# A new order of the four compute engines in a fused cross-attention and FP4 feed-forward kernel, with the first norm's apply on GpSimd

## Chip, core and metric

One core of one Trainium2 chip. The metric is the device time of one execution in microseconds; lower is better. The time before is 290.3 us, the median of 3 runs (286.28 to 292.41).

## What is computed

Per batch item (32 of them, 128 tokens by 128 features): a layer norm of x, cross-attention of the normed x over a context of 128 keys in 16 heads of 8 features with a masked softmax, a residual sum; then a second layer norm, a feed-forward of 352 hidden features whose activations and weights are rounded to FP4 in blocks of 16, and a second residual sum.

```python
x = x + _L0_xattn_ref(ctx_2048, _layernorm(x, axis=-1), L0_xattn_b, itok_Bx1_68_817)
x = x + _L0_ffn_ref(_layernorm(x, axis=-1), L0_ffn_w_gate, L0_ffn_w_up, L0_ffn_w_down)

# inside: attention
logits = jnp.einsum('bhqd,bhkd->bhqk', Q, Kh) + b
weights = jax.nn.softmax(logits + MASK_VALUE * (1.0 - valid)[:, None, None, :], axis=-1)
out = jnp.einsum('bhqk,bhkd->bhqd', weights, Vh)

# inside: feed-forward; fp4_linear rounds both operands, scale = max|block| / 6
gate = fp4_linear(x, w_gate); y = fp4_linear(x, w_up)
h = jax.nn.silu(gate) * y
return fp4_linear(h, w_down)
```

## The kernel before

All of x and the context are loaded at the start by SP's queue and stay in SBUF; results are written over x and stored two items at a time. One item is one tile of 128 rows. Each engine runs a hand-written list, `step(t)`, for t from -4 to B + 5 with B = 32; each entry of the list names the item it works on as t plus a constant, so an engine works on several items in one step. The order inside a step is the order of the program text; between engines, and between dependent instructions of one engine, semaphores are waited for (`wait(eng, semaphore, count)` does nothing for a count of 0 or less). There is one buffer each for most tiles, and `rows_ps`, `s_ps`, `st_ps`, `gate_ps` and `up_ps` in PSUM are used in turn by several steps.

The path of one item, with the names used below and the lines before:

- VectorE takes the statistics of x (bn_stats L646, bn_aggr L660). GpSimd makes slope and shift from them in four small operations that serve both norms at once (ln_var L368, ln_pow L372, ln_slope L380, ln_shift L384). ScalarE applies the first norm, **q_f** (L425). GpSimd copies q_f into q_split (L303, "q copy") and subtracts the rounded part (L327, "q subtraction"). ScalarE copies the keys into k_split, GpSimd subtracts (L339).
- TensorE transposes q_split and k_split into rows_ps (L699); ScalarE copies them out as q_rows and k_rows (L391). TensorE makes scores (L709) in two halves; VectorE takes their maxima (MAX0 L580, MAX1 L613), writes them in two parts into q_split (NM_H L624, NM_L L637); q_split is transposed again ("qm"), copied to qm_rows, and TensorE makes the transposed scores (L713), whose exponentials are taken by ScalarE (L403, L438).
- TensorE weighs the values (L725; GpSimd's "v copy" lays them out), ScalarE copies o_cols, TensorE transposes them (L795), VectorE normalizes (O_SUM L619, o_norm L630), GpSimd adds to x (x_all L360), VectorE takes the second statistics (L668, L677).
- ScalarE applies the second norm into g_in (L418). The rounding: block maximum (AMAX L538), scale (L543), inverse (L545) on VectorE, g_scaled (L334) on GpSimd, g_abs (L463) on ScalarE, g_shifted (L551) and g_grid (L553) on VectorE, gq (L319) on GpSimd. g_in also holds the hidden features of the item two before, so one rounding serves both (`H_LAG` = 2).
- TensorE transposes gq (L815), ScalarE copies gq_t (L391), then the gate (L832), up (L845) and down (L767) products, ScalarE's tanh (L469), VectorE's GATE (L688) and F_H (L588), and at last the output add (OUT L652).

`keep_busy(10)` and `keep_warm(8)` are matmuls without use, at the start and the end. The weights are rounded and transposed once, in the first steps.

Of the kernel before, what the change touches and what calls it, by code (L numbers as in the profile page):

```python
# [5 lines left out]
F32 = mybir.dt.float32  # L6
# [17 lines left out]
def cross_attention_fp4_ffn(nc, x, ctx, seq_len, key_bias, w_gate, w_up, w_down, out):  # L24
    B, S, U = x.shape
    DH = 8
# [31 lines left out]
    with ExitStack() as stack:  # L58
# [105 lines left out]
        q_act = sem("q_act")  # L164
# [45 lines left out]
        FIRST_STEP, LAST_STEP = -4, B + 5  # L210
# [67 lines left out]
        def _(pool):  # L278
# [34 lines left out]
            def step(t):  # L313
                n = t - 3
                if in_grid(n):

                    wait(pool, grid_vec[G_GRID], n + 1)
                    wait(pool, gq_turned, n)
                    nc.gpsimd.tensor_tensor(blocks(gq[:, 0:G]), blocks(g_grid[:, :]), each_block(g_scale[:, :]), ALU.mult).then_inc(gq_pool, 1)  # L319
                n = t + 3  # L320
                if here(n):

                    wait(pool, q_act, n + 1)
                    wait(pool, qm_turned, n - 2)
                    copy(q_split[:, n % 3, :, 0:2, :], times(heads(q_f[:, n % 2, :]), 2)).then_inc(q_prep[Q_H], 1)
                    wait(pool, q_prep[Q_H], n + 1)
                    nc.gpsimd.tensor_tensor(q_split[:, n % 3, :, 2, :], heads(q_f[:, n % 2, :]), q_split[:, n % 3, :, 0, :].bitcast(F32),  # L327
                                            ALU.subtract).then_inc(q_prep[Q_L], 1)
                n = t - 2
                if in_grid(n):  # L330

                    wait(pool, grid_vec[G_INV], n + 1)
                    wait(pool, grid_vec[G_SHIFTED], n)
                    nc.gpsimd.tensor_tensor(blocks(g_scaled[:, :]), blocks(g_in[:, :]), each_block(g_inv[:, :]), ALU.mult).then_inc(grid_vec[G_SCALED], 1)  # L334
                n = t + 2
                if here(n):

                    wait(pool, k_high, n + 1)
                    nc.gpsimd.tensor_tensor(k_split[:, n % 2, :, 1, :], heads(kv_all[:, n, 0:U]), k_split[:, n % 2, :, 0, :].bitcast(F32),  # L339
                                            ALU.subtract).then_inc(k_low, 1)  # L340
                n = t
# [9 lines left out]
                if t == 1:  # L351

                    pool.wait_ge(w_vec[G_GRID], 1)
                    nc.gpsimd.tensor_tensor(blocks(w_raw[:, :]), blocks(w_grid[:, :]), each_block(w_scale[:, :]),
                                            ALU.mult).then_inc(w_pool, 1)
                n = t - 1
                if here(n):

                    wait(pool, res_vec[O_NORM], n + 1)
                    nc.gpsimd.tensor_tensor(x_all[:, n, :], o_norm[:, :], x_all[:, n, :], ALU.add).then_inc(res_vec[O_RES], 1)  # L360
                n = t + 4
                if in_norms(n):
# [26 lines left out]
        def _(act):  # L389
# [7 lines left out]
            def step(t):  # L397
                n = t - 1
                if here(n):

                    wait(act, st_done[1], n + 1)
                    wait(act, pv_done, n - 1)
                    nc.scalar.activation(probs[:, n % 2, 1], st_ps[:, :, :, :].rearrange("p e i q -> p (e i) q"), ACT.Exp).then_inc(exp_done[1], 1)  # L403
                n = t
# [5 lines left out]
                n = t - 2  # L410
                if here(n):

                    wait(act, shift_pool, n + LN_LAG + 1)
                    wait(act, grid_vec[G_SCALED], n)
                    wait(act, res_vec[O_RES], n + 1)
                    if n == 0:
                        act.wait_ge(vec_const, VEC_CONSTANTS)
                    nc.scalar.activation(g_in[:, 0:U], x_all[:, n, :], ACT.Identity, bias=ln_shift[:, LN2:LN2 + 1],  # L418
                                         scale=ln_slope[:, 0, LN2:LN2 + 1]).then_inc(xn_act, 1)
                n = t + 3  # L420
                if here(n):
# [5 lines left out]
                n = t - 1  # L427
                if here(n):

                    wait(act, pv_done, n + 1)  # L430
                    wait(act, o_turned, n)
                    copy(o_cols[:, :], o_ps[:, 0, :]).then_inc(o_kept, 1)
                n = t
                if here(n):

                    wait(act, st_done[0], n + 1)
                    wait(act, pv_done, n - 1)
                    nc.scalar.activation(probs[:, n % 2, 0], st_ps[:, :, :, :].rearrange("p e i q -> p (e i) q"), ACT.Exp).then_inc(exp_done[0], 1)  # L438
                if t == 2:

                    act.wait_ge(w_turned, 2)
                    copy(w_gate_t[:, :], gate_ps[:, 0:IP]).then_inc(w_kept, 1)
                    copy(w_up_t[:, :], up_ps[:, 0:IP]).then_inc(w_kept, 1)
                    act.wait_ge(w_turned, 3)
                    copy(w_down_t[:, :, :].rearrange("p c n -> p (c n)"), gate_ps[:, 0:IP]).then_inc(w_kept, 1)
                n = t - 3
                if in_grid(n):

                    wait(act, gq_turned, n + 1)
                    wait(act, up_done, upto(n))  # L450
                    wait(act, down_done, upto(n - H_LAG))
                    copy(gq_t[:, :, :].rearrange("p c s -> p (c s)"), gq_ps).then_inc(gq_kept, 1)
                n = t + 2
                if here(n):

                    wait(act, q_turned, n + 1)
                    wait(act, scores_done[1], n - 1)
                    copy(q_rows[:, n % 2], rows_ps[:, :, :]).then_inc(q_kept, 1)
                n = t - 2
# [4 lines left out]
                n = t - 3  # L464
                if here(n):

                    wait(act, gate_done, n + 1)
                    wait(act, ffn_vec[F_GATE], n)
                    nc.scalar.activation(th[:, :], gate_ps[:, 0:I], ACT.Tanh, scale=0.5).then_inc(tanh_done, 1)  # L469
                n = t + 2  # L470
                if here(n):

                    wait(act, k_turned, n + 1)
                    wait(act, st_done[1], n - 2)
                    copy(k_rows[:, n % 3], rows_ps[:, :, :]).then_inc(k_kept, 1)
                if t == 0:

                    act.wait_ge(w_vec[G_SCALED], 1)
                    nc.scalar.activation(w_abs[:, :], w_scaled[:, :], ACT.Abs, scale=ROUND_FACTOR).then_inc(w_abs_done, 1)
                n = t + 3  # L480
                if here(n):
# [11 lines left out]
                    copy(k_split[:, n % 2, :, 3, 0:2], bm_parts[:, n, :].bitcast(F32).unsqueeze(1).broadcast_to((P, H, 2))).then_inc(k_bias, 1)  # L493

# [3 lines left out]
        def _(dve):  # L498
# [75 lines left out]
            def step(t):  # L574
                n = t + 1
# [5 lines left out]
                n = t - 4  # L581
# [7 lines left out]
                if t == -2:  # L589
                    dve.wait_ge(w_loaded, 16 * 5)  # L590
                    w_step(G_AMAX, G_SCALE, G_INV)
                n = t - 2
                if in_grid(n):
# [5 lines left out]
                    wait(dve, grid_vec[G_SCALED], n)  # L599
                    grid(n, G_AMAX)  # L600
                n = t - 2
                if in_grid(n):

                    grid(n, G_SCALE)
                n = t - 2
                if in_grid(n):

                    grid(n, G_INV)
                n = t + 1
                if here(n):  # L610

# [266 lines left out]
```

## Time and profile before

| | |
|---|---|
| median of 3 runs | 290.3 us (286.28 to 292.41) |
| the profiled execution | 288.42 us, its span 286.6 us |
| mean granted clock of TensorE | 0.994 of full speed |
| TensorE matmul busy | 249.5 us (87% of the span) |
| VectorE busy | 241.6 us (84%) |
| ScalarE busy | 218.0 us (76%) |
| GpSimd busy | 193.4 us (67%) |

The span runs from the first to the last instruction of the profiled execution. In the rows, PE is TensorE's matmul, PEld its weight load, DVE VectorE, ACT ScalarE, POOL GpSimd, SPq SyncE's queue. A number in square brackets behind a timeline row is idle time ahead of the instruction and who ended it. Matmuls are pipelined and their ends are modelled, so a busy TensorE is not one at its peak. Idle time of an engine that doesn't set the pace costs nothing.

### The profile page before, as it was taken

To read this page: it belongs to the slowest core of one execution; us is meant where nothing else is said; L and a number is where in the kernel's file an instruction comes from. 1 tells how busy PE (TensorE), PEld (TensorE's weight loads), DVE (VectorE), ACT (ScalarE), POOL (GpSimd) and SP (SyncE) were. 2 spreads that over 40 slices of the span, in tenths; PEclk is the share of its full clock that TensorE was granted. 3 is DMA by queue.
4 is the path that set the end of the run, shared out by engine and by line. 5 is a ranking of instruction groups with operands and counts; after the bars stand their busy time and mean duration, and the time that the engine had idled before them with its cause. 6 is when DMAs were issued, how large, how long until landed. Compare 5 with 4: busy or idle time off the path is not lost. (4 is left out here: it accounts for less than half of the span.)

```text
span 286.6 us, 9314 instructions
## 1 busy us (share of the span) xinstructions
PE 249.5 (87%) x3291; PEld 194.5 (68%) x3291; DVE 241.6 (84%) x608; ACT 218.0 (76%) x426; POOL 193.4 (67%) x400
## 2 busy tenths in 40 slices
PE   0699786889999999999999999999999999876985
PEld 0598674667777776777777777777777777655775
DVE  5454577999999999999999999999999999867551
ACT  2415678999999998999999999999999998773230
POOL 5613556777777777777777777777777776665331
PEclk9999999999999999999999999999999999999799
DMA  4996000000000000000000000000000000000000
GB/s 123 317 327 192 2 3 1 2 2 0 3 22 3 18 2 22 2 19 2 22 3 18 2 23 2 21 1 22 3 21 0 21 3 22 0 22 0 22 18 21
DMA packets 11582, 9.55 MB, mean 33 GB/s; under 512 B 720, under 2 KB 10768, under 8 KB 11536
## 3 DMA queue, kind: packets, MB, share of 16 engines
q1 hardware_dynamic: 11536, 8.95, 10.5%
q8 instruction: 27, 0.44, 0.7%
q14 instruction: 19, 0.16, 0.2%
HBM read 6.85 MB, written 2.10 MB: 31 GB/s over the span
## 5 line engine op out<-in xcount | busy, mean ns | idle before, releaser
L709 PEld LDWEIGHTS s_ps<-k_rows,q_rows 26*128 26x128 f32 x512 | 34.5, 190 | 24.0 <-ACT k_rows L391 15.6
L699 PE MATMUL rows_ps<-ident_f,q_split 128*128 128x128 f32 x256 | 41.0, 284 | 8.6 <-POOL q_split L327 8.6
L368 POOL TENSOR_TENSOR ln_var<-ln_mv,eps 128x2 f32<-128x2 f32 x37 | 17.3, 468 | 43.4 <-DVE ln_mv L677 36.0
L709 PE MATMUL s_ps<-k_rows,q_rows 26*128 26x128 f32 x512 | 43.5, 288 | 3.1 <-DVE neg_max L580 1.5
L580 DVE TENSOR_REDUCE neg_max<-s_ps 128x8 f32<-128x1024 f32 x32 | 39.0, 1219 | 7.7 <-PE s_ps L709 7.7
L403 ACT ACTIVATE probs<-st_ps 128x1024 f32<-128x1024 f32 x32 | 32.7, 1023 | 13.8 <-PE st_ps L713 13.8
L713 PE MATMUL st_ps<-qm_rows,k_rows 28*128 28x128 f32 x512 | 42.4, 283 | 0.0
L334 POOL TENSOR_TENSOR g_scaled<-g_in,g_inv 128x480 f32<-128x480 f32 x34 | 34.1, 1004 | 11.3 <-DVE g_inv L545 9.4
L613 DVE TENSOR_REDUCE neg_max<-s_ps 128x8 f32<-128x1024 f32 x32 | 37.3, 1167 | 4.2 <-PE s_ps L709 4.2
L438 ACT ACTIVATE probs<-st_ps 128x1024 f32<-128x1024 f32 x32 | 32.8, 1026 | 9.0 <-PE st_ps L713 9.0
L832 PE MATMUL gate_ps<-w_gate_t,gq_t 128*128 128x352 f32 x64 | 27.7, 514 | 13.6 <-ACT gq_t L391 13.6
L319 POOL TENSOR_TENSOR gq<-g_grid,g_scale 128x480 f32<-128x480 bf16 x34 | 34.1, 1004 | 6.3 <-DVE g_grid L553 6.3
L725 PE MATMUL o_ps<-probs,v_pad 128*32 128x128 f32 x1024 | 34.6, 276 | 2.6 <-ACT probs L403 2.5
L699 PEld LDWEIGHTS rows_ps<-ident_f,q_split 128*128 128x128 f32 x256 | 28.9, 143 | 10.7 <-issue 8.6
L713 PEld LDWEIGHTS st_ps<-qm_rows,k_rows 28*128 28x128 f32 x512 | 33.5, 185 | 1.2 <-issue 1.2
L725 PEld LDWEIGHTS o_ps<-probs,v_pad 128*32 128x32 f32 x1024 | 26.0, 109 | 7.0 <-ACT probs L403 3.9
L391 ACT ACTIVATE gq_t<-gate_ps 128x512 f32<-128x512 f32 x34 | 20.2, 593 | 12.3 <-PE gate_ps L815 12.3
L372 POOL TENSOR_TENSOR ln_pow<-ln_var,half_neg 128x2 f32<-128x2 f32 x37 | 26.0, 702 | 2.9
L538 DVE TENSOR_REDUCE g_inv<-g_in 128x30 f32<-128x480 f32 x34 | 22.2, 653 | 6.3 <-ACT g_in L418 3.3
L767 PE MATMUL up_ps<-w_down_t,gq_t 128*128 128x128 f32 x192 | 27.5, 280 | 0.0
L845 PE MATMUL up_ps<-w_up_t,gq_t 128*128 128x352 f32 x64 | 26.6, 498 | 0.3
L551 DVE SCALAR_TENSOR_TENSOR g_shifted<-g_abs,g_scaled 128x480 f32<-128x480 bf16 x34 | 21.9, 644 | 5.6 <-ACT g_abs L463 5.6
(94 smaller groups left out, 593.7 us busy)
## 6 DMA issues: line engine op xcount, KB each, us to landing
kv_all<-in_ctx_dram SPq DMA_DIRECT2D x1, 3072.0 KB, 21.0
out_dram<-x_all SPq DMA_DIRECT2D x16, 128.0 KB, 1.8
kv_all<-in_ctx_dram SPq DMA_DIRECT2D x1, 768.0 KB, 7.2
x_all<-in_x_dram SPq DMA_DIRECT2D x1, 384.0 KB, 5.3
kv_all<-in_ctx_dram SPq DMA_DIRECT2D x1, 256.0 KB, 3.6
w_raw<-in_L_ffn_w_down_dram SPq DMA_DIRECT2D x1, 176.0 KB, 4.1
x_all<-in_x_dram SPq DMA_DIRECT2D x1, 128.0 KB, 2.2
w_raw<-in_L_ffn_w_gate_dram SPq DMA_DIRECT2D x1, 128.0 KB, 3.3
```

The costliest lines, as they stand in the source:

```text
L319: nc.gpsimd.tensor_tensor(blocks(gq[:, 0:G]), blocks(g_grid[:, :]), each_block(g_scale[:, :]), ALU.mult).then_inc(gq_pool, 1)
L334: nc.gpsimd.tensor_tensor(blocks(g_scaled[:, :]), blocks(g_in[:, :]), each_block(g_inv[:, :]), ALU.mult).then_inc(grid_vec[G_SCALED], 1)
L403: nc.scalar.activation(probs[:, n % 2, 1], st_ps[:, :, :, :].rearrange("p e i q -> p (e i) q"), ACT.Exp).then_inc(exp_done[1], 1)
L438: nc.scalar.activation(probs[:, n % 2, 0], st_ps[:, :, :, :].rearrange("p e i q -> p (e i) q"), ACT.Exp).then_inc(exp_done[0], 1)
L580: nc.vector.tensor_reduce(neg_max[:, 0:HC], scores, AX_X, ALU.max, negate=True).then_inc(max_vec[MAX0], 1)
L613: nc.vector.tensor_reduce(neg_max[:, HC:H], scores, AX_X, ALU.max, negate=True).then_inc(max_vec[MAX1], 1)
L699: last = nc.tensor.transpose(rows_ps[:, i, :], src[:, 4 * i:4 * i + 4].rearrange("p h s d -> p (h s d)").bitcast(F32), ident_f[:, :])
L709: last_s = nc.tensor.matmul(s_ps[:, e, i, :], q_rows[at, n % 2, i, :], k_rows[at, n % 3, i, :], start=True, stop=True)
L713: last_t = nc.tensor.matmul(st_ps[:, e, i, :], k_rows[at, m % 3, i, :], qm_rows[at, i, :], start=True, stop=True)
L725: last = nc.tensor.matmul(o_ps[32 * i:32 * i + 32, 0, c * P:(c + 1) * P], v_pad[:, p, i, 64 * e + 32 * c:64 * e + 32 * c + 32], probs[:, p ...
L767: last = nc.tensor.matmul(down_ps, gq_t[:, 1 + c, :], w_down_t[:, c, :], start=(c == 0), stop=(c == IC - 1))
L832: nc.tensor.matmul(gate_ps[:, 0:I], gq_t[:, 0, :], w_gate_t[:, 0:I], start=True, stop=True).then_inc(gate_done, 1)
```

## The change

The four lists are put in another order, and entries get other constants. What is computed stays, and every instruction but one stays on its engine with its operands: q_f moves from ScalarE's ACTIVATE (scale and bias per row) to a GpSimd `tensor_scalar` with the same two per-row values, and its semaphore q_act becomes q_pool. Steps run from -5 to B + 9. The orders, as item relative to each engine's own t:

- **VectorE before:** MAX0 +1, F_H -4, AMAX -2, scale -2, inverse -2, MAX1 +1, O_SUM -1, NM_H +1, o_norm -1, NM_L +1, bn_stats +4, OUT -6, bn_aggr +4, second bn_stats -1, g_shifted -2, second bn_aggr -1, g_grid -2, GATE -3.
- **VectorE after:** MAX0 +2, second bn_stats -1, bn_aggr +4, OUT -6, second bn_aggr -1, GATE -3, g_shifted -2, bn_stats +5, g_grid -2, MAX1 +2, F_H -3, NM_H +2, O_SUM 0, AMAX -1, o_norm 0, scale -1, NM_L +2, inverse -1.
- **GpSimd before:** gq -3, q copy +3, q subtraction +3, g_scaled -2, k subtraction +2, v copy 0, x_all -1, the four of the norms +4.
- **GpSimd after:** q_f +4, q copy +4, v copy +2, q subtraction +4, x_all 0, g_scaled -1, k subtraction +4, the four of the norms +5, gq -1.
- **ScalarE before:** second exponential -1, qm_rows 0, g_in -2, q_f +3, o_cols -1, first exponential 0, gq_t -3, q_rows +2, g_abs -2, tanh -3, k_rows +2, k_split +3.
- **ScalarE after:** tanh -6, qm_rows -2, g_abs -5, k_split +1, o_cols -3, q_rows 0, first exponential -2, g_in -4, k_rows 0, gq_t -5, second exponential -2.
- **TensorE before:** scores +1 with transposed scores -1, qm 0, down -6, weigh -1, scores +1 with transposed scores 0, o -1, gq -3, q +2, gate -3, k +2, up -3.
- **TensorE after:** up -6, down -8, k 0, o -3, gq -5, scores 0 with transposed scores -2, gate -5, qm -1, weigh -2, q +1, scores 0 with transposed scores -1.

Some waits come with it: g_abs for the g_grid of the item before, MAX1 for NM_L, down for F_H, and at the first and last four items some of TensorE's transposes for the copies before them. The useless matmuls at the start are the same in number; those at the end are four groups of 8 in each of the last 8 steps instead of in each of the last 5. The core of the diff:

```diff
-        FIRST_STEP, LAST_STEP = -4, B + 5
+        FIRST_STEP, LAST_STEP = -5, B + 9
...
@@ gpsimd, step @@
+                n = t + 4
+                if here(n):
+
+                    wait(pool, shift_pool, n + 1)
+                    wait(pool, q_prep[Q_L], n - 1)
+                    nc.gpsimd.tensor_scalar(q_f[:, n % 2, :], x_all[:, n, :], ln_slope[:, 0, LN1:LN1 + 1], ln_shift[:, LN1:LN1 + 1],
+                                            ALU.mult, ALU.add).then_inc(q_pool, 1)
...
                     wait(pool, ln_pool[POW_ROOT], n + 1)
-                    wait(pool, q_act, min(n, B))
+                    wait(pool, q_pool, min(n, B))
...
@@ scalar, step @@
-                n = t + 3
-                if here(n):
-
-                    wait(act, shift_pool, n + 1)
-                    wait(act, q_prep[Q_L], n - 1)
-                    nc.scalar.activation(q_f[:, n % 2, :], x_all[:, n, :], ACT.Identity, bias=ln_shift[:, LN1:LN1 + 1],
-                                         scale=ln_slope[:, 0, LN1:LN1 + 1]).then_inc(q_act, 1)
...
                     wait(act, grid_vec[G_SCALED], n + 1)
+                    wait(act, grid_vec[G_GRID], n)
                     nc.scalar.activation(g_abs[:, :], g_scaled[:, :], ACT.Abs, scale=ROUND_FACTOR).then_inc(grid_abs, 1)
...
@@ tensor, step @@
-                if t >= B + 1:
+                if t >= B + 2:
                     keep_warm(8)
```

## Rows read from the trace of the kernel before

**Rows 1.** Timeline of VectorE, one step: start us, duration us, engine, line, operation, tile

```profile
149.07 1.22 DVE L580 TENSOR_REDUCE neg_max<-s_ps 128x8 f32<-128x1024 f32 x1
150.21 0.51 DVE L588 SCALAR_TENSOR_TENSOR g_in<-gated,up_ps 128x352 f32<-128x352 f32 x1
150.81 0.65 DVE L538 TENSOR_REDUCE g_inv<-g_in 128x30 f32<-128x480 f32 x1
151.50 0.18 DVE L543 TENSOR_SCALAR g_scale<-g_inv 128x30 f32<-128x30 f32 x1
151.72 0.34 DVE L545 RECIPROCAL g_inv<-g_scale 128x30 f32<-128x30 f32 x1
151.98 1.16 DVE L613 TENSOR_REDUCE neg_max<-s_ps 128x8 f32<-128x1024 f32 x1
...
154.56 0.64 DVE L551 SCALAR_TENSOR_TENSOR g_shifted<-g_abs,g_scaled 128x480 f32<-128x480 bf16 x1
...
155.24 0.66 DVE L553 SCALAR_TENSOR_TENSOR g_grid<-g_abs,g_shifted 128x480 bf16<-128x480 bf16 x1
155.82 0.52 DVE L688 SCALAR_TENSOR_TENSOR gated<-th,gate_ps 128x352 f32<-128x352 f32 x1
156.25 1.22 DVE L580 TENSOR_REDUCE neg_max<-s_ps 128x8 f32<-128x1024 f32 x1
```

**Rows 2.** Windows: stretch, length, busy us per engine (x instructions), PEclk, DMA share, GB/s

```profile
56.00:242.00 186.00, 174.43 (x2377) 132.54 (x2378) 180.54 (x462) 168.87 (x335) 143.20 (x283) 1.00 0.04 11
```

**Rows 3.** Timeline of TensorE, one step, columns as in rows 1

```profile
158.91 0.60 PE L815 MATMUL gate_ps<-ident_f,gq 128*128 128x128 f32 x4
...
160.35 0.86 PE L832 MATMUL gate_ps<-w_gate_t,gq_t 128*128 128x352 f32 x2 [0.40 <-ACT gq_t L391]
161.04 0.60 PE L699 MATMUL rows_ps<-ident_f,k_split 128*128 128x128 f32 x4
...
162.35 0.32 PE L709 MATMUL s_ps<-k_rows,q_rows 26*128 26x128 f32 x1
```

**Rows 4.** Waits, 56 to 242 us: total us, times, longest us

```profile
POOL ln_var L368 <- DVE ln_mv L677: 29.0, 26, 1.1
PEld gate_ps L832 <- ACT gq_t L391: 16.5, 26, 0.6
```

**Rows 5.** Timeline of GpSimd, the step of rows 1

```profile
152.14 1.00 POOL L334 TENSOR_TENSOR g_scaled<-g_in,g_inv 128x480 f32<-128x480 f32 x1
...
155.44 0.51 POOL L368 TENSOR_TENSOR ln_var<-ln_mv,eps 128x2 f32<-128x2 f32 x1 [1.12 <-DVE ln_mv L677]
156.03 0.70 POOL L372 TENSOR_TENSOR ln_pow<-ln_var,half_neg 128x2 f32<-128x2 f32 x1
...
157.24 1.00 POOL L319 TENSOR_TENSOR gq<-g_grid,g_scale 128x480 f32<-128x480 bf16 x1
```

**Rows 6.** Lines of ScalarE, whole span: busy us, mean ns, then idle before

```profile
L463 ACT ACTIVATE g_abs<-g_scaled 128x480 bf16<-128x480 f32 x34 | 20.8, 613 | 3.4 <-POOL g_scaled L334 3.1
...
L425 ACT ACTIVATE q_f<-x_all,ln_shift,ln_slope 128x128 f32<-128x128 f32 x32 | 15.4, 482 | 6.8 <-POOL ln_shift L384 6.8
```

**Rows 7.** Lines of GpSimd, 56 to 242 us

```profile
L334 POOL TENSOR_TENSOR g_scaled<-g_in,g_inv 128x480 f32<-128x480 f32 x26 | 26.1, 1005 | 3.5 <-DVE g_inv L545 1.6
...
L360 POOL TENSOR_TENSOR x_all<-o_norm,x_all 128x128 f32<-128x128 f32 x26 | 11.9, 457 | 1.1
...
L303 POOL TENSOR_SCALAR q_split<-q_f 128x256 fp32r<-128x256 f32 x25 | 10.1, 405 | 1.2
L303 POOL TENSOR_SCALAR v_pad<-kv_all 128x128 f32<-128x128 f32 x26 | 7.8, 298 | 0.0
```

**Rows 8.** Timeline of the end, TensorE and SP's queue

```profile
283.63 1.95 PE L738 MATMUL s_ps<-ident_b 128*128 128x128 bf16 x32
...
284.15 0.37 SPq L271 DMA_DIRECT2D out_dram<-x_all  x1
```

**Rows 9.** Timeline of GpSimd near the start

```profile
8.42 0.19 POOL L368 TENSOR_TENSOR ln_var<-ln_mv,eps 128x2 f32<-128x2 f32 x1
```

More of the change, by code:

```diff
@@ L409, in step @@
                     copy(qm_rows[:, :, :], rows_ps[:, :, :]).then_inc(qm_kept, 1)
[L410 to L419, printed above, removed]
@@ L433, in step @@
[L433 to L445, printed above, removed]
@@ L446, in step @@
[L446 to L458, printed above, removed]
@@ L470, in step @@
[L470 to L480, printed above, removed]
+                n = t + 1
                 if here(n):
@@ new lines, in step @@
+                if n == 0:
+                    masks()
+                n = t - 6
+                if here(n):
+                    wait(dve, down_done, n + 1)
+                    wait(dve, up_done, upto(n + H_LAG + 1))
+                    nc.vector.tensor_tensor(x_all[:, n, :], down_ps, x_all[:, n, :], ALU.add).then_inc(out_vec, 1)
+                n = t - 1
+                if here(n):
+                    wait(dve, res_vec[LN2_STATS], n + 1)
+                    wait(dve, shift_pool, n + LN_LAG)
+                    nc.vector.bn_aggr(ln_mv[:, LN2, :], ln2_stats[:, :]).then_inc(res_vec[LN2_AGGR], 1)
@@ L740, in step @@
             def step(t):
-                n, m = t + 1, t - 1
+                n = t - 6
+                if here(n):
+                    wait(pe, ffn_vec[F_H], n)
+                    wait(pe, out_vec, n - H_LAG)
+                    wait(pe, gq_kept, n + 1)
+                    nc.tensor.matmul(up_ps[:, 0:I], gq_t[:, 0, :], w_up_t[:, 0:I], start=True, stop=True).then_inc(up_done, 1)
+                if t >= B + 2:
+                    keep_warm(8)
+                n = t - 8
+                if here(n):
+                    wait(pe, gq_kept, n + H_LAG + 1)
+                    wait(pe, out_vec, n)
+                    wait(pe, ffn_vec[F_H], upto(n + 2))
+                    for c in range(IC):
+                        last = nc.tensor.matmul(down_ps, gq_t[:, 1 + c, :], w_down_t[:, c, :], start=(c == 0), stop=(c == IC - 1))
+                    last.then_inc(down_done, 1)
@@ new lines, in step @@
+                if in_grid(n):
+                    wait(pe, gq_pool, n + 1)
+                    wait(pe, ffn_vec[F_GATE], upto(n))
+                    if n == 0:
+                        pe.wait_ge(w_kept, 3)
+                    for c in range(1 + IC):
+                        last = nc.tensor.transpose(gq_ps[:, c * P:(c + 1) * P], gq[:, c * P:(c + 1) * P], ident_f[:, :])
+                    last.then_inc(gq_turned, 1)
+                if t >= B + 2:
+                    keep_warm(8)
+                n, m = t, t - 2
@@ L750, in step @@
                 scores_and_turned(n, m, 0)
-                if -1 <= t < 2:
+                if 0 <= t < 3:
                     keep_busy(10)
-                n = t
+                n = t - 5
+                if here(n):
+                    wait(pe, gq_kept, n + 1)
+                    nc.tensor.matmul(gate_ps[:, 0:I], gq_t[:, 0, :], w_gate_t[:, 0:I], start=True, stop=True).then_inc(gate_done, 1)
+                n = t - 1
                 if here(n):
@@ L833, in step @@
-                n = t + 2
-                if here(n):
-                    wait(pe, k_low, n + 1)
-                    wait(pe, k_bias, n + 1)
-                    wait(pe, q_kept, n + 1)
-                    turn(k_split[:, n % 2], k_turned)
-                n = t - 3
-                if here(n):
-                    wait(pe, ffn_vec[F_H], n)
-                    wait(pe, out_vec, n - H_LAG)
-                    nc.tensor.matmul(up_ps[:, 0:I], gq_t[:, 0, :], w_up_t[:, 0:I], start=True, stop=True).then_inc(up_done, 1)
```

358 lines of the change are left out of this document (193 added, 165 removed).

## The prediction

> **What bounds the kernel now.** I read the windows by stage first, then VectorE's timeline over one step, the waits, GpSimd and TensorE around the same step, and the end. Between 56 and 242 us the kernel repeats one step 26 times: the first maximum L580 comes back after 156.25 - 149.07 = 7.18 us [rows 1], and 186 us / 26 = 7.15 agrees [rows 2]. That stretch is two thirds of the span. In it VectorE is busy 180.54 of 186 us, ScalarE 168.87, GpSimd 143.20 [rows 2]. TensorE's 174.43 counts overlapping matmuls; it waits for ScalarE's gq_t copy at each step (0.40 us before the gate matmul [rows 3], 16.5 us in 26 steps at its weight loads [rows 4]). GpSimd idles 1.12 us a step before ln_var [rows 4, 5]. VectorE waits for nobody in those rows: its 18 instructions follow each other, so its own chain sets the 7.18 us, and what the other engines save is worth nothing until VectorE's chain gets shorter.
>
> It has slack of one kind. Instructions that don't need each other overlap a little: L688 lasts 0.52 and its successor starts 0.43 us after it; L580 lasts 1.22 and the next starts 1.14 after it [rows 1]. Where the next instruction reads what the one just before it wrote, it starts late: L588 to L538 takes 0.60 for the same 128x352 size as L688's 0.43; L538 to L543 takes 0.69 for 0.65 of work; L543 to L545 0.22 for 0.18 [rows 1].
>
> **VectorE's new order.** It puts one unrelated instruction into each of these gaps: the copy of the maxima and the sum's reciprocal between F_H (L588) and the block maximum (L538), o_norm between L538 and L543, the low part of the maxima between L543 and L545. Gains: 0.60 - 0.43 = 0.17; 0.69 - (0.65 - 0.08) = 0.12; 0.22 - (0.18 - 0.08) = 0.12; together 0.41 us. The pair L551 and L553 keeps one instruction between (0.68 from start to start now [rows 1]), and L668 and L677 get two, so no new neighbours depend on each other. VectorE alone would need 7.18 - 0.41 = 6.77 us a step.
>
> The Trainium skill, VectorE: DVE Perf Modes, section The DRAIN you can't avoid, says that chained operations cost the same with a semaphore after each as with one at the end. By that rule the 0.41 us would be nothing and the step stay 7.18. The same-size pair 0.60 against 0.43 speaks against it here, so the sum goes by the row; the rule's case is a rival below.
>
> **ScalarE** loses q_f, 0.482 us [rows 6]. It has idle time, so this alone is worth nothing; it gives the new order room. Its g_abs gets one more wait, for the g_grid of the item before, which is a step old by then; behind it stand the k_split copies, q_rows and the exponentials, and nobody waits longer for those.
>
> **GpSimd** takes q_f. The trace has no GpSimd operation with two scalars from memory. Nearest rows: the copy of the same 128x128 with two constants, 0.298; the broadcast copy to 256, 0.405; the subtraction with two tensor inputs 128x128, about L360's 0.457; the 480-wide product, 1.005 [rows 7]. Lower end 0.30, upper end 1.0; it is by shape nearest to the first, and two loads of a scalar come on top, so I take 0.40. The copy to q_split now stands right behind it and waits for it (0.08, the handoff from L545's end at 152.06 to L334 at 152.14 [rows 1, 5]), and the subtraction that stood right behind that copy now has the v copy between, which gives about as much back. GpSimd's own sum: 7.18 - 1.12 = 6.06, plus 0.40 = 6.46 us, under 6.77.
>
> Its waits are for shift_pool and for a q subtraction two items back, both earlier in GpSimd's own queue. Behind q_f in that queue stand the q_split copies, the v copy, x_all's sum and g_scaled; the last two are what VectorE waits for. The tightest circle I find runs through both engines: g_grid, gq, q_f, q copy, v copy, q subtraction, x_all, g_scaled, ScalarE's g_abs, g_shifted, g_grid. Its work: 1.005 twice (gq has g_scaled's size) + 0.40 + 0.405 + 0.298 + 0.457 twice (the q subtraction has x_all's size) [rows 7] + 0.613 [rows 6] + 0.64 + 0.66 [rows 1] = 5.94 us, four handoffs at 0.08, and 0.1 for the bn_stats between g_shifted and g_grid (an estimate): 6.4 us. That leaves 0.4 to 6.77.
>
> **TensorE.** The gq transposes and the gate matmul are 160.35 - 158.91 = 1.44 us apart, the k transposes and the scores that read k_rows 162.35 - 161.04 = 1.31 [rows 3]; ScalarE's copy lies in each. In the new order the o and gq transposes stand behind the k transposes, and the scores between gq and gate, so both copies are covered but for 0.1 to 0.3 us (an estimate: the two spans less the work that now stands in them). TensorE's need is at most 7.18 - 0.40 = 6.78, less where the second wait shrinks too. By my addition along the new order its scores have to start about 1.1 us before the maximum that reads them, for tanh, g_abs and the o transposes to come in time; nothing in the new waits holds it back by more than the gq product, so I expect it to get there. If it doesn't, VectorE waits at GATE or g_shifted.
>
> **How much per step.** Three engines and a circle end between 6.4 and 6.8. I take 6.85: VectorE's 6.77 plus 0.08 for waits that the fits leave. Gain 0.33 us over 27 steps (the 26 and one's worth of half-full ones) = 8.9 us.
>
> **Start and end.** The labels run from -5 to B + 9 instead of -4 to B + 5, but that is mostly another count. By the code an item's output add comes 7 steps after its first maximum, in the twelfth of 18 places; it will come 8 steps after, in the fourth. Taken as about 0.7 and 0.2 of a step (an estimate) that is 7.7 x 7.18 = 55 and 8.2 x 6.77 = 56 us: as deep as before. In the first steps each link waits for the one before; the new order changes which, and I cost the start at nothing, within 2 us either way. No transfer moves on SP's queue: the loads come first as before, stores follow out_vec. At the end 32 warming matmuls follow the last down product, 1.95 us, and run beside the last add and the store from 284.15, whose end makes the span's 286.6 [rows 8]. By the new code it is 88 (24 more in the step of the last down product, 32 in each of two steps behind it), at 0.061 us 5.4 us: 283.63 + 5.4 = 289.0, or 2.4 us past the old end. They hide behind nothing, so I add 2.4.
>
> Sum: 288.42 (the profiled execution, 286.6 span and 1.8 around it) - 8.9 + 2.4 = 281.9 us. The median of the runs, 290.3, is 0.65% over that execution; the same ratio would make 283.7.
>
> **The rivals.**
> The pairs cost nothing: a reduction or a reciprocal starts late whatever stands before it, or another engine ends where VectorE did. Step 7.1 to 7.18; 288.42 - 0.08 x 27 + 2.4 = 288.7 to 288.42 + 2.4 = 290.8 us. For it: VectorE's idle time is only 5.5 of 186 us [rows 2], so half of what I gain is overlap, not idle time. Against it: 0.60 and 0.43 us for one size. The rule of VectorE: DVE Perf Modes in the Trainium skill, told above, comes out here.
>
> q_f is dear. The circle has 7.18 - 6.4 = 0.78 to give before the old step is reached, so at 1.0 us the step is 6.4 + 0.6 = 7.0 and the gain falls to 0.18 x 27 = 4.9: 288.42 - 4.9 + 2.4 = 285.9 us. From about 1.2 us on it decides the other way; no row for 128 elements is near that.
>
> Slower: the four norm operations behind g_grid. In GpSimd's new order they stand directly before gq, and ln_var waits for L677, which VectorE now does just before g_shifted and g_grid. When alone ln_var takes 0.19 us [rows 9]; in the steady step it takes 0.51 and ends at 155.95, when L553 ends (155.24 + 0.66 = 155.90) [rows 1, 5]: it seems held by VectorE's operation on two tensors. If the rest are held so, gq starts late and everything behind it in the circle. From 155.44 to gq's start it takes 1.8 us now [rows 5]. If 0.78 us of it lies behind g_grid the step is 7.18; if pow, slope and shift all do (157.24 - 156.03 = 1.21), 6.4 + 1.2 = 7.6, and 288.42 + 0.42 x 27 + 2.4 = 302 us. Against it: ln_var would start about 0.3 us before g_shifted, so pow, whose inputs are two columns, is under way by then, and I expect 0.1 to 0.35 us behind g_grid: step 6.5 to 6.75, under VectorE's.
> The Trainium skill, SBUF — State Buffer, section Who interferes with whom, says that a VectorE instruction with two SBUF inputs contends with a GpSimd instruction that reads SBUF. The stretched ln_var agrees with it.
>
> **How the numbers follow.** 2% of 288.4 is 5.8 us, about what a measurement of this kernel can tell from no change; the line is 282.6. The forecast, steps of 6.7 to 7.0 us and 276 to 286 us (288.42 - 0.48 x 27 + 2.4 = 277.9 and 288.42 - 0.18 x 27 + 2.4 = 285.9, with the start's 2 us), gets 0.62; its middle lies just under the line, and a shorter start or a part of the warming that is hidden would help, so 0.45 of it counts as faster and 0.17 as the same. The pairs for nothing get 0.14, the same. The dear q_f gets 0.08, half same, half slower. The held norms, or TensorE that doesn't get ahead, get 0.16, a quarter of it the same. Faster 0.45, same 0.39, slower 0.16. For 8 in 10 the range reaches from 275 (step 6.65, a shorter start) through the no-gain cases to 292.
>
> **What the profile will show.** Right: the first maximum comes back after 6.8 to 6.9 us; L538, L543 and L545 start under 0.02 us of idle time; q_f on GpSimd lasts 0.3 to 0.5; ln_var idles under 0.8 us a step; TensorE's wait for gq_t falls under 0.3. Wrong: VectorE waits for g_abs, tanh or the o transposes at every step (TensorE not ahead, or gq late); gq starts more than 0.5 us after g_grid's end (norms held); q_f over 0.8; or the step is short and the start or the end grew by more than 4 us. The last useless matmuls should end about 5 us after the last down product starts its copy out; if the store still ends last, the 2.4 us are wrong.

## The result, and the profile after

The changed kernel takes 275.3 us (median of 4 runs, 273.14 to 277.71) against 289.3 (286.28 to 292.41) before: ratio 0.952, 95% interval 0.940 to 0.965. The ratio leaves out one slow execution of each kernel (292.41 and 277.71, each more than 1.5% above its kernel's fastest), and the profile after is of the slow one. The forecast was 281.9 with a range from 275 to 292: the median lies 0.3 us above the lower end, and the fastest execution, 273.14, below it. The profiled execution took 277.71 us, 10.7 less than the 288.42 of before.

The page, busy time and the granted clock in 40 slices of 6.9 us:

```profile
PE 253.8 (92%) x3387; PEld 202.3 (73%) x3387; DVE 231.8 (84%) x608; ACT 204.3 (74%) x394; POOL 210.8 (76%) x432
...
PEclk9999995799999999999999999999999999999999
```

The stretch of 26 nearly equal steps, from the first maximum at 53.46 us to the one at 228.29 (columns as in [rows 2]); the same maxima stood at 55.35 and 242.41 before:

```profile
53.46:228.29 174.83, 173.39 (x2381) 135.28 (x2382) 171.31 (x462) 158.37 (x311) 156.07 (x307) 1.00 0.04 11
```

174.83 us stand where 187.06 did: 12.2 us saved, 6.72 us a step where it was 7.19. The start is 1.9 us shorter (55.35 to 53.46). From the last of these maxima to the end it takes 275.7 - 228.29 = 47.4 us where it took 286.6 - 242.41 = 44.2: 3.2 longer. Together -12.2 - 1.9 + 3.2 = -10.9 of the span.

VectorE's step (answers [rows 1]):

```profile
140.89 1.16 DVE L590 TENSOR_REDUCE neg_max<-s_ps 128x8 f32<-128x1024 f32 x1
...
142.51 0.49 DVE L624 SCALAR_TENSOR_TENSOR gated<-th,gate_ps 128x352 f32<-128x352 f32 x1
142.92 0.66 DVE L561 SCALAR_TENSOR_TENSOR g_shifted<-g_abs,g_scaled 128x480 f32<-128x480 bf16 x1
143.50 0.29 DVE L634 BATCH_NORM_STATS2 ln_stats<-x_all 128x6 f32<-128x128 f32 x1
143.70 0.64 DVE L563 SCALAR_TENSOR_TENSOR g_grid<-g_abs,g_shifted 128x480 bf16<-128x480 bf16 x1
144.26 1.22 DVE L643 TENSOR_REDUCE neg_max<-s_ps 128x8 f32<-128x1024 f32 x1
145.60 0.52 DVE L651 SCALAR_TENSOR_TENSOR g_in<-gated,up_ps 128x352 f32<-128x352 f32 x1
146.04 0.17 DVE L656 CAST q_split<-neg_max 128x16 fp32r<-128x16 f32 x1
146.11 0.25 DVE L662 RECIPROCAL o_inv<-o_ps 128x16 f32<-128x16 f32 x1
146.28 0.60 DVE L548 TENSOR_REDUCE g_inv<-g_in 128x30 f32<-128x480 f32 x1
146.79 0.28 DVE L684 TENSOR_TENSOR o_norm<-o_ps,o_inv 128x128 f32<-128x128 f32 x1
146.99 0.34 DVE L553 TENSOR_SCALAR g_scale<-g_inv 128x30 f32<-128x30 f32 x1
147.24 0.17 DVE L695 TENSOR_TENSOR q_split<-neg_max,q_split 128x16 fp32r<-128x16 f32 x1
147.36 0.34 DVE L555 RECIPROCAL g_inv<-g_scale 128x30 f32<-128x30 f32 x1
147.62 1.16 DVE L590 TENSOR_REDUCE neg_max<-s_ps 128x8 f32<-128x1024 f32 x1
```

The maximum comes back after 147.62 - 140.89 = 6.73 us. Read the starts, not the durations: F_H (L651) to its successor 0.44, the block maximum (L548) to its successor 0.51. F_H itself starts 1.34 us after the second maximum (L643), where a successor that has nothing to wait for starts 1.14 later, as in [rows 1]: 0.2 us of wait. VectorE's own need is thus 6.73 - 0.2 = 6.53 us.

GpSimd's step (answers [rows 5]):

```profile
142.74 0.20 POOL L367 TENSOR_TENSOR ln_var<-ln_mv,eps 128x2 f32<-128x2 f32 x1 [0.26 <-DVE ln_mv L618]
143.01 1.13 POOL L373 TENSOR_TENSOR ln_pow<-ln_var,half_neg 128x2 f32<-128x2 f32 x1
...
144.66 1.01 POOL L400 TENSOR_TENSOR gq<-g_grid,g_scale 128x480 f32<-128x480 bf16 x1
145.65 0.45 POOL L319 TENSOR_SCALAR q_f<-x_all,ln_slope,ln_shift 128x128 f32<-128x128 f32 x1
...
146.83 0.46 POOL L341 TENSOR_TENSOR q_split<-q_f,q_split 128x128 fp32r<-128x128 f32 x1
```

q_f takes 0.45. gq starts at 144.66, 0.32 after g_grid's end (143.70 + 0.64).

TensorE, with ScalarE's copy of the keys (answers [rows 3]), and the waits from 56 to 224 us (answers [rows 4]):

```profile
145.23 0.60 PE L710 MATMUL rows_ps<-ident_f,k_split 128*128 128x128 f32 x4
...
145.88 0.60 PE L809 MATMUL gate_ps<-ident_f,gq 128*128 128x128 f32 x4
146.52 0.32 PE L720 MATMUL s_ps<-k_rows,q_rows 26*128 26x128 f32 x1
...
147.17 0.86 PE L829 MATMUL gate_ps<-w_gate_t,gq_t 128*128 128x352 f32 x2
```

```profile
145.87 0.60 ACT L407 ACTIVATE k_rows<-rows_ps 128x512 fp32r<-128x512 f32 x1 [0.44 <-PE rows_ps L710]
```

```profile
PEld s_ps L720 <- ACT k_rows L407: 6.3, 24, 0.3
...
POOL ln_var L367 <- DVE ln_mv L618: 5.6, 22, 0.3
...
PEld gate_ps L829 <- ACT gq_t L407: 0.7, 3, 0.2
```

The wait for gq_t has gone (16.5 us at the weight loads before, 0.7 now). Half of the wait for k_rows is left: 145.87 + 0.60 = 146.47, and the scores start at 146.52; at the weight loads it is 6.3 us in 24 steps, 0.26 each. Before, from 56 to 242 us, it was 0.52 each:

```profile
PEld s_ps L709 <- ACT k_rows L391: 13.4, 26, 0.7
```

The end (answers [rows 8]):

```profile
270.37 5.08 PE L749 MATMUL s_ps<-ident_b 128*128 128x128 bf16 x88
```

```profile
270.57 0.29 DVE L612 TENSOR_TENSOR x_all<-up_ps,x_all 128x128 f32<-128x128 f32 x1 [3.69 <-PE up_ps L768]
```

The useless matmuls end at 275.45, 4.6 us after the last add.

### The profile page after: what moved, and what is told of

Same layout as the page of the kernel before. It is cut to its first block, busy times and chain, and to the rows that moved or that the text cites. A ratio compares the mean times of both kernels' runs of the same rounds, so it can differ in the third digit from the quotient of the medians.

```text
span 275.7 us, 9592 instructions
## 1 busy us (share of the span) xinstructions
PE 253.8 (92%) x3387; PEld 202.3 (73%) x3387; DVE 231.8 (84%) x608; ACT 204.3 (74%) x394; POOL 210.8 (76%) x432
## 3 DMA queue, kind: packets, MB, share of 16 engines
HBM read 6.85 MB, written 2.10 MB: 32 GB/s over the span
## 4 chain that ended last, share of the span: by engine, by line
DVE 42%; issue 25%; PE 17%; POOL 12%; DMA 1%; ACT 1%; DVEq 1%; POOLq 1%; SPq 0%
DVE neg_max L643 10%; DVE g_grid L563 5%; DVE g_shifted L561 5%; PE rows_ps L710 4%; PE up_ps L744 4%; DVE gated L624 3%; POOL gq L400 3%; POOL g_scaled L353 3%; PE s_ps L720 2%; DVE o_norm L684 2%; DVE ln_stats L596 2%; PE s_ps L749 2%; DVE g_scale L553 2%; POOL ln_pow L373 2%; PE o_ps L736 2%
## 5 line engine op out<-in xcount | busy, mean ns | idle before, releaser
L710 PE MATMUL rows_ps<-ident_f,q_split 128*128 128x128 f32 x256 | 42.1, 289 | 7.4 <-POOL q_split L341 4.1
L643 DVE TENSOR_REDUCE neg_max<-s_ps 128x8 f32<-128x1024 f32 x32 | 39.0, 1219 | 9.2 <-PE s_ps L720 9.2
L710 PEld LDWEIGHTS rows_ps<-ident_f,q_split 128*128 128x128 f32 x256 | 30.3, 146 | 21.4 <-issue 10.3
L724 PE MATMUL st_ps<-qm_rows,k_rows 28*128 28x128 f32 x512 | 43.0, 286 | 0.0
L373 POOL TENSOR_TENSOR ln_pow<-ln_var,half_neg 128x2 f32<-128x2 f32 x37 | 35.8, 968 | 3.0 <-POOL ln_var L367 0.2
L736 PE MATMUL o_ps<-probs,v_pad 128*32 128x128 f32 x1024 | 35.4, 280 | 0.2 <-ACT probs L503 0.2
L736 PEld LDWEIGHTS o_ps<-probs,v_pad 128*32 128x32 f32 x1024 | 26.6, 111 | 6.1 <-ACT probs L503 5.2
L768 PEld LDWEIGHTS up_ps<-w_down_t,gq_t 128*128 128x128 f32 x192 | 26.0, 191 | 5.5
L407 ACT ACTIVATE k_rows<-rows_ps 128x512 fp32r<-128x512 f32 x32 | 19.1, 596 | 13.9 <-PE rows_ps L710 13.8
L758 PE MATMUL up_ps<-w_up_t,gq_t 128*128 128x352 f32 x64 | 27.4, 509 | 0.1
L809 PE MATMUL gate_ps<-ident_f,gq 128*128 128x128 f32 x136 | 20.9, 276 | 6.3 <-POOL gq L400 5.6
```

Of the source, the lines that this page charges most:

```text
L407: return nc.scalar.activation(o, i, ACT.Copy)
L643: nc.vector.tensor_reduce(neg_max[:, HC:H], scores, AX_X, ALU.max, negate=True).then_inc(max_vec[MAX1], 1)
L710: last = nc.tensor.transpose(rows_ps[:, i, :], src[:, 4 * i:4 * i + 4].rearrange("p h s d -> p (h s d)").bitcast(F32), ident_f[:, :])
L724: last_t = nc.tensor.matmul(st_ps[:, e, i, :], k_rows[at, m % 3, i, :], qm_rows[at, i, :], start=True, stop=True)
L736: last = nc.tensor.matmul(o_ps[32 * i:32 * i + 32, 0, c * P:(c + 1) * P], v_pad[:, p, i, 64 * e + 32 * c:64 * e + 32 * c + 32], probs[:, p ...
L768: last = nc.tensor.matmul(down_ps, gq_t[:, 1 + c, :], w_down_t[:, c, :], start=(c == 0), stop=(c == IC - 1))
```

## The experiments

A step is given as the mean of the last 15 intervals between first maxima, from VectorE's timeline, single longer ones included; it is 7.18 us before and 6.72 after. The kernel before had a median of 292.2 us (285.96 to 292.5) beside pairs_back, before_filled, before_qf_pool and after_qf_act, of 286.9 (285.95 to 290.0) beside one_pair, two_pairs and qf_twice, and of 288.5 (286.44 to 292.27) beside the other four.

### Do dependent neighbours cost time?

**pairs_back**: the new kernel with the dependent pairs of the old order.

```diff
 MAX1
-F_H, NM_H, O_SUM, AMAX, o_norm, scale, NM_L, inverse
+NM_H, O_SUM, F_H, AMAX, scale, inverse, o_norm, NM_L
 MAX0
```

> The changed kernel with one thing undone on VectorE: F_H, block maximum, scale and inverse stand directly behind one another again (the copy of the maxima and O_SUM go in front of F_H, o_norm and NM_L behind the inverse). Its step is 6.73 us in the changed kernel, of which VectorE works about 6.5 and waits 0.2 ahead of F_H. Theory (dependent neighbours cost 0.17 + 0.12 + 0.12 us): VectorE needs 6.5 + 0.41 = 6.9 to 7.0 us and waits for nobody; the step is 6.9 to 7.0, the time 5 to 8 us over the changed kernel's 275. Rival (the pairs cost nothing, another engine's new order made the gain): step stays 6.73, time within 2 us of the changed kernel.

293.7 us, step 7.35. In the right direction but 0.4 us too long, because the order makes more than the three pairs: NM_H now reads what MAX1 just wrote and starts 1.25 us after it, O_SUM starts 0.28 us after that copy (0.07 in the new kernel), and NM_L comes so late that TensorE waits for it (16.5 us in 21 steps). Too much moved at once to price the pairs, so two narrower kernels followed.

**one_pair**: only F_H and the block maximum are neighbours.

```diff
-F_H, NM_H, O_SUM, AMAX, o_norm, scale, NM_L, inverse
+F_H, AMAX, NM_H, O_SUM, scale, o_norm, NM_L, inverse
```

> The new kernel with one dependent pair put back on VectorE: the block maximum stands right behind F_H, which writes what it reads; every other dependent pair keeps at least one instruction between. Theory (a dependent neighbour starts late): F_H to block maximum is 0.60 to 0.62 us from start to start, where F_H to the copy of the maxima is 0.44 in the new kernel; VectorE needs 6.53 + 0.17 = 6.70 us, still under TensorE's 6.73, so the step stays 6.73 to 6.77 and F_H starts earlier behind the second maximum (1.15 to 1.25 us instead of 1.34). Rival (the reduction itself is late, whatever stands before it, or pairs cost nothing): 0.43 to 0.45 us from start to start, step 6.73, F_H at 1.34.

281.9 us (ratio 0.984, 0.967 to 1.001), step 6.86. VectorE's timeline:

```profile
141.40 1.22 DVE L643 TENSOR_REDUCE neg_max<-s_ps 128x8 f32<-128x1024 f32 x1
142.54 0.51 DVE L651 SCALAR_TENSOR_TENSOR g_in<-gated,up_ps 128x352 f32<-128x352 f32 x1
143.14 0.65 DVE L548 TENSOR_REDUCE g_inv<-g_in 128x30 f32<-128x480 f32 x1
143.71 0.32 DVE L672 CAST q_split<-neg_max 128x16 fp32r<-128x16 f32 x1
143.93 0.24 DVE L678 RECIPROCAL o_inv<-o_ps 128x16 f32<-128x16 f32 x1
```

The pair costs what was said: 143.14 - 142.54 = 0.60 from start to start against 0.44. F_H starts 1.14 behind the maximum, so VectorE waits for nobody here. The step is longer than the expected 6.73 to 6.77 for another reason: the copy of the maxima (L672) takes 0.32 instead of 0.17, and the next instruction starts 0.22 instead of 0.07 after it. Pair and copy are 0.16 + 0.15 on 6.53 = 6.84. What lengthens the copy stands in the last section.

**two_pairs**: block maximum, scale and inverse in a row, no other dependent neighbours.

```diff
-NM_H, O_SUM, AMAX, o_norm, scale, NM_L, inverse
+NM_H, O_SUM, NM_L, o_norm, AMAX, scale, inverse
```

> The new kernel with block maximum, scale and inverse in a row on VectorE, and no other dependent neighbours. Theory (a dependent neighbour starts late): block maximum to scale 0.69 and scale to inverse 0.21 us from start to start, 0.24 us more of VectorE's time, 6.77 us a step, and F_H as early as it can be (1.14 to 1.2 us behind the second maximum): the step is 6.77 to 6.85. Rival (pairs cost nothing): block maximum to scale 0.52 and scale to inverse 0.10 us, step 6.73.

VectorE's timeline:

```profile
142.88 0.64 DVE L548 TENSOR_REDUCE g_inv<-g_in 128x30 f32<-128x480 f32 x1
143.56 0.18 DVE L553 TENSOR_SCALAR g_scale<-g_inv 128x30 f32<-128x30 f32 x1
143.77 0.34 DVE L555 RECIPROCAL g_inv<-g_scale 128x30 f32<-128x30 f32 x1
```

0.68 and 0.21 from start to start, as expected of a dependent neighbour that starts late; the rival, that pairs cost nothing, had 0.52 and 0.10 and is out. The step bears this out less: its mean is 6.81, but two of the fifteen are 7.11 and 7.24, for a reason that was not followed, and the others 6.70 to 6.76, under the 6.77 that was the least expected and hardly over the changed kernel's 6.72. The time, 275.2 us, can't be told from the changed kernel's.

### Do the parts help the old order alone?

**before_filled**: the old kernel with three independent instructions moved into VectorE's gaps.

```diff
-F_H, AMAX, scale, inverse, ..., NM_L, bn_stats, OUT, bn_aggr, second bn_stats
+F_H, bn_stats, AMAX, OUT, scale, bn_aggr, inverse, ..., NM_L, second bn_stats
```

> The kernel before with VectorE's list alone changed: bn_stats of the first norm goes between F_H and the block maximum, the output add between block maximum and scale, bn_aggr between scale and inverse. Theory (VectorE's dependent neighbours set the step): VectorE needs 7.18 - 0.41 = 6.77; step 6.8 to 7.0, as TensorE and ScalarE keep their old lists and then wait for each other, time 280 to 285 us. Rival (the old lists of the other engines end at the same place): step 7.1 to 7.2, time 286 to 290. Second rival (the moved output add and statistics make VectorE wait for TensorE): step over 7.2.

291.1 us (287.73 to 293.06), step 7.26: no gain. The gaps are filled (F_H to its successor 0.43 us), but the second bn_stats now waits, as VectorE's timeline has it:

```profile
153.94 0.29 DVE L668 BATCH_NORM_STATS2 ln_stats<-x_all 128x6 f32<-128x128 f32 x1 [0.47 <-POOL x_all L360]
```

The three fillers had stood between o_norm and the second statistics and covered the way through GpSimd's x_all and back. The gap went from one place to another. The new order fills the gaps and avoids this, since its second statistics are those of the item before the one that it normalizes (-1 against 0).

**before_qf_pool**: the old kernel with q_f on GpSimd, right before the q copy.

```diff
+nc.gpsimd.tensor_scalar(q_f[:, n % 2, :], x_all[:, n, :], ln_slope[...], ln_shift[...], ALU.mult, ALU.add)
...
-nc.scalar.activation(q_f[:, n % 2, :], x_all[:, n, :], ACT.Identity, bias=ln_shift[...], scale=ln_slope[...])
```

> The kernel before with q_f alone moved: ScalarE's operation becomes GpSimd's two-scalar operation directly ahead of the q copy, all lists otherwise as they were. Theory (VectorE sets the step, GpSimd has 1.12 us of idle time): q_f lasts 0.45 us, GpSimd's wait ahead of ln_var falls to about 0.6 us, step stays 7.15 to 7.2, time within 1% of before. Rival (GpSimd's queue is on the circle through g_scaled already): step 7.4 to 7.6, time 295 to 300.

295.9 us, step 7.44: slower by 0.26, as the rival had it. GpSimd's and VectorE's timelines:

```profile
145.88 0.51 POOL L372 TENSOR_TENSOR ln_var<-ln_mv,eps 128x2 f32<-128x2 f32 x1 [1.12 <-DVE ln_mv L674]
```

```profile
144.79 0.30 DVE L665 BATCH_NORM_STATS2 ln_stats<-x_all 128x6 f32<-128x128 f32 x1 [0.19 <-POOL x_all L364]
```

0.45 us more work, and the idle time before ln_var is still the 1.12 of [rows 5]. It was no room: x_all releases VectorE's second bn_stats (L665 here), which stands ahead of g_shifted and of the second aggregate, and this aggregate releases ln_var. What is put before x_all moves all of it.

### Does q_f, or GpSimd, set the new step?

**after_qf_act**: the new kernel with q_f back on ScalarE.

```diff
-nc.gpsimd.tensor_scalar(q_f[:, n % 2, :], ...)
...
+nc.scalar.activation(q_f[:, n % 2, :], ...)
```

> The changed kernel with q_f back on ScalarE, directly behind g_in, ahead of k_rows, where ScalarE idles 0.44 us a step. Theory (TensorE's circle through k_rows sets the step of 6.73; GpSimd's place for q_f is only one that has room): step 6.7 to 6.85, time within 1% of the changed kernel. Rival 1 (GpSimd's circle sets it): GpSimd is 0.45 us shorter and the step falls to 6.5 to 6.6. Rival 2 (ScalarE has no room): k_rows comes late, step 7.0 or more, time 282 and over.

276.0 us, step 6.73, as the theory of TensorE's list had it: the step neither falls to 6.5 (GpSimd's circle) nor grows to 7.0 (no room on ScalarE).

**qf_twice**: the new kernel with q_f computed twice, the first time into a tile that nobody reads.

```diff
+nc.gpsimd.tensor_scalar(q_spare[:, n % 2, :], x_all[:, n, :], ...)
 nc.gpsimd.tensor_scalar(q_f[:, n % 2, :], x_all[:, n, :], ...)
```

> The new kernel with q_f computed twice on GpSimd, the first time into a spare tile that nobody reads. The place where a dear q_f would have been felt: GpSimd idles 0.26 us of 6.73 before ln_var, and a second q_f adds about 0.45 less 0.08 of overlap = 0.37. Theory (GpSimd's room is only that idle time, because its other waits are already closed): step 6.84 to 6.95. Rival (the circle through GpSimd and VectorE has more room, as ln_pow is no longer held once it starts later): step 6.73 to 6.78.

275.5 us, step 6.73: the rival was right. GpSimd's and VectorE's timelines:

```profile
139.52 0.19 POOL L370 TENSOR_TENSOR ln_var<-ln_mv,eps 128x2 f32<-128x2 f32 x1
139.79 0.70 POOL L376 TENSOR_TENSOR ln_pow<-ln_var,half_neg 128x2 f32<-128x2 f32 x1
```

```profile
139.81 0.68 DVE L564 SCALAR_TENSOR_TENSOR g_shifted<-g_abs,g_scaled 128x480 f32<-128x480 bf16 x1
```

The idle time before ln_var is gone and ln_pow takes 0.70 where it took 1.13: it starts 0.02 us before g_shifted here, 0.09 after it in the changed kernel. 0.26 + 0.43 is more than the second q_f. Where q_f stands, and even what it costs up to the double, is worth nothing in the new order.

### What sets the 6.73?

**warm_before_s0** and **warm_before_s1**: three useless matmuls a step on TensorE, before the first half of the scores (where it waits for k_rows) or before the second half (where it doesn't).

```diff
 n, m = t, t - 2
+if 4 <= n < B:
+    wait(pe, max_vec[MAX1], n)
+    keep_warm(3)
...
 n, m = t, t - 1
+if n >= 4: keep_warm(3)
```

> The changed kernel with three useless 128x128 bf16 matmuls (about 0.18 us) a step on TensorE for items 4 to 31, between the gq transposes and the first scores, where TensorE waits 0.2 us for ScalarE's k_rows copy. Theory (the step of 6.73 us is TensorE's circle: its matmuls, and the wait for k_rows behind the k transposes): they lie in that wait; step 6.73 to 6.8. Rival (VectorE sets the step, TensorE has room everywhere): step 6.73, and the same for the next run too.

> The same three matmuls a step, but between the q transposes and the second scores, where TensorE waits for nobody. Theory (TensorE's circle sets the step): step 6.73 + 0.18 = 6.9 to 6.95, span 5 to 6 us longer than the changed kernel's. Rival (VectorE sets it): step stays 6.73 as long as 0.2 us of room are there.

277.7 us and a step of 6.73 in the first; 282.2 us and 6.89 in the second, where VectorE's wait at F_H grows (waits from 70 to 225 us). Each is one execution, so the steps are compared and not the times; the granted clock of the steady stretch is 1.00 in both.

```profile
DVE g_in L651 <- PE up_ps L768: 6.3, 22, 0.6
```

F_H starts 1.46 us after the second maximum here (148.33 - 146.87), 1.34 in the changed kernel. The same work costs nothing in the k_rows wait and 0.16 us outside it: TensorE's list, with the 0.26 us that it waits for k_rows, sets the new step, and VectorE follows.

**k_before_down**: the k transposes before the down product, so that it covers the k_rows copy.

```diff
-up, down, k, o, gq
+up, k, down, o, gq
```

> The changed kernel with TensorE's k transposes ahead of the down product instead of behind it, so that k_rows is copied while down runs. The wait for k_rows (0.2 us) goes; but F_H waits for down, which ends 0.44 us later. Theory A (TensorE's circle alone sets the step): 6.5 to 6.6, time 269 to 271. Theory B (a second circle, down, F_H, g_grid, gq, gq transposes, lies just under it): F_H waits 0.5 us or more, the step stays 6.7 to 6.8, time 275 to 277.

276.43 and 280.73 us, step 6.85 (6.94 and 6.70 in turn), against 6.5 to 6.6 by theory A and 6.7 to 6.8 by theory B. Down ends later, and F_H needs it (waits from 70 to 225 us):

```profile
DVE g_in L651 <- PE up_ps L780: 7.8, 22, 0.8
```

That is 0.35 a step, less than the 0.5 of theory B, but of its kind: one wait was exchanged for another. No order tried was shorter than 6.72.

### The end

**no_trailing_warm**: the new kernel without the useless matmuls behind the last down product (the cut shows three of the four groups; the one ahead of the down product runs up to B + 7).

```diff
-if t >= B + 2:
+if B + 2 <= t <= B + 6:
     keep_warm(8)
```

> The changed kernel without the useless matmuls behind the last down product (88 of them, 5.1 us). Theory (they run 2.2 us past the store and end the span): span 2 to 2.5 us shorter, 273 us against 275.3, step as before. Rival (the store or the end of the program comes as late anyway): no difference.

273.6 us (ratio 0.944, 0.931 to 0.956), the lowest time here. Its last add:

```profile
269.35 0.29 DVE L612 TENSOR_TENSOR x_all<-up_ps,x_all 128x128 f32<-128x128 f32 x1 [3.69 <-PE up_ps L768]
```

The span ends at 271.9, 271.9 - 269.64 = 2.3 us behind this add, and 275.7 - 270.86 = 4.8 behind it in the changed kernel: the matmuls cost 2.6 us (4.84 less 2.26). The two ratios' intervals overlap, so by the ratios alone the two versions aren't told apart. At equal mean granted clock the times come near the 2.6: 270.75 against 273.14 at 0.994, 273.32 against 275.25 and 275.41 at 0.981.

## Why the prediction was right, and where not

**The direction and its main mechanism held.** Dependent neighbours cost 0.13 to 0.17 us from start to start: F_H 0.60 against 0.44 (one_pair), the block maximum 0.68 against 0.51 (two_pairs), the scale 0.21 (two_pairs) against 0.08 in after_qf_act, where nothing holds it. The Trainium skill, VectorE: DVE Perf Modes, section The DRAIN you can't avoid, has chained operations cost the same with a semaphore after each as with one at the end. For a reader that stands right behind its writer the measured 0.60 against 0.44 for the same F_H decides. Every reader here also waits for its writer's semaphore, so whether the data or the wait makes it late is not separated.

**VectorE's 6.77 was mis-sized; it needs 6.53.** Start to start, before and after: F_H 0.60 to 0.44 (said: 0.17 less), block maximum 0.69 to 0.51 (said 0.12 less, is 0.18), scale 0.22 to 0.25 (said 0.12 less; GpSimd's q subtraction took it back, see below). Together 0.31 of the 0.41. Not foreseen: the copy of the maxima, 0.29 us to its successor before and 0.07 after, 0.22 less; and the four statistics, the output add and g_shifted, 1.44 us before (from the start of bn_stats L646 at 153.80 to g_grid at 155.24) and 1.32 after, 0.12 less, a part of it the handoff from x_all at which L668 started late. 7.18 - 0.31 - 0.22 - 0.12 = 6.53.

**"VectorE waits for nobody in those rows: its own chain sets the 7.18 us" was too simple**, and so was GpSimd's sum, which took the 1.12 us before ln_var off as free. before_qf_pool and before_filled show a second circle (a chain of waits that comes back to its own start one step later) as long as VectorE's, through x_all, the second statistics, the rounding and back. That the forecast still came out on the right side rests on the new order opening this circle too; the prediction had no term for that, and here it was lucky. GpSimd's x_all and the second bn_stats that reads it, before and after:

```profile
153.87 0.46 POOL L360 TENSOR_TENSOR x_all<-o_norm,x_all 128x128 f32<-128x128 f32 x1
154.35 0.29 DVE L668 BATCH_NORM_STATS2 ln_stats<-x_all 128x6 f32<-128x128 f32 x1
```

```profile
147.25 0.49 POOL L347 TENSOR_TENSOR x_all<-o_norm,x_all 128x128 f32<-128x128 f32 x1
148.70 0.28 DVE L596 BATCH_NORM_STATS2 ln_stats<-x_all 128x6 f32<-128x128 f32 x1
```

Before, bn_stats starts 0.02 us after x_all's end; in the new order it has 0.96 us of room.

**The step was said to be 6.85 from VectorE; it is 6.72 and TensorE's.** The prediction had TensorE's need as "at most 6.78" with 0.1 to 0.3 us of a copy uncovered: 6.72 and 0.26. Its wait for gq_t fell under 0.3, as said, and VectorE waits for g_abs in one step (0.5 us) and never for tanh, so TensorE got ahead. How much of this the new lists of TensorE and ScalarE bring by themselves is read from the waits only; no run put them back alone. The first maximum comes back a little earlier than the 6.8 to 6.9 that were to be seen.

**GpSimd**: q_f 0.45 (said 0.40), gq 0.32 behind g_grid (said 0.1 to 0.35), ln_var's idle time 0.26 (said under 0.8). That pow would be "under way by then" was wrong: it starts 0.09 after g_shifted and is held. The rival of a dear q_f had no ground: the circle stood a doubled one.

**Start and end**: the start was costed at nothing within 2 us and is 1.9 shorter in the profile, but that holds by luck, since the granted clock fell there. Between the fifth and the sixth first maximum (42.47 to 53.46 us) it is 0.60 on average, and the stretch takes 10.99 us; the same stretch takes 8.29 in qf_twice and 8.21 in k_before_down, at a granted clock of 1.00. The sixth maximum stands at 49.97 and 49.33 us in those two, over 5 us ahead of the 55.35 of before: without the fall the new start is mis-sized by more than its 2 us. What shortens it was not tested. The trailing matmuls were put at 2.4 us and cost 2.6; the rest of the end grew by 0.6.

The profiled execution lies 4.2 us under the forecast (the median 6.6): 12.2 instead of 8.9 from the steps is 3.3, the start 1.9, the end 0.8 the other way, and 0.2 lies around the span.

## What to carry to other kernels

Read VectorE's timeline from start to start: in this kernel a reader right behind its writer starts 0.13 to 0.17 us later than an unrelated instruction would, and a neighbour is free only if nothing was covered by it at its old place. Idle time of another engine is room only if nothing that it waits for depends on its own work of the same step; adding a known piece of work there shows it. When one engine's list gets shorter, look which engine's list is next (here TensorE's, 0.45 us below), since the rest of the gain ends there.

## What was not expected of the hardware

A small copy or scale on VectorE that starts while a GpSimd operation runs is held until that ends. In the kernel before, GpSimd and VectorE:

```profile
153.10 0.45 POOL L339 TENSOR_TENSOR k_split<-kv_all,k_split 128x128 fp32r<-128x128 f32 x1
```

```profile
153.21 0.38 DVE L624 CAST q_split<-neg_max 128x16 fp32r<-128x16 f32 x1
```

The copy ends at 153.59, 0.04 after the subtraction (153.55). In the changed kernel the copy takes 0.17 and the scale L553 0.34 (146.99 to 147.33), beside the q subtraction that ends at 147.29: 0.04 again. In one_pair the copy ends at 144.03, and GpSimd's v copy at 143.99. The Trainium skill, SBUF — State Buffer, section Who interferes with whom, has VectorE's copies, casts and tensor_scalar among the operations that can take the port pair shared with GpSimd, and whoever comes first keeps it for the whole instruction; these ends agree. So the new order won 0.22 us at the copy and lost what it had gained at the scale, by where GpSimd happened to be. In after_qf_act, with q_f off GpSimd, it is the other way about (VectorE):

```profile
144.90 0.30 DVE L656 CAST q_split<-neg_max 128x16 fp32r<-128x16 f32 x1
...
145.96 0.17 DVE L553 TENSOR_SCALAR g_scale<-g_inv 128x30 f32<-128x30 f32 x1
```

The copy ends at 145.20, 0.04 after GpSimd's q copy (144.75 + 0.41), and the scale is clear. The step is 6.73 all the same, as TensorE sets it. In before, the changed kernel, one_pair and after_qf_act, between 70 and 220 us, every such copy or scale that has 0.18 us or more of GpSimd's operation ahead of it ends 0.02 to 0.05 us after it.

GpSimd is delayed too: ln_pow takes 1.13 us when it starts 0.09 after g_shifted (which runs to 143.58), and 0.70 when it starts 0.02 before it. The 0.43 between them is less than the 0.57 us that g_shifted still had to run, so when ln_pow is let go is not shown.

In the changed kernel's profile the granted clock falls in two slices (digits 5 and 7 in the page's row, 41 to 55 us), behind two in which TensorE was busy for 8 and 6 tenths; the granted clock of before reads 9 in those slices. The run with the highest mean clock (0.994) took 273.14 us, the three at 0.981 took 275.25 to 277.71. What brings the fall about was not tried.
